# A four-layer conv and attention network: the order of the work within and across the steps of its linear attention passes

## The chip, the cores and the metric

One core of a Trainium2 chip runs the kernel. The metric is the device time of one execution in microseconds (us), taken as the median of several runs. Times within the execution are counted from the start of its span.

## The reference

The input x is 256 images of 256 channels and 7 x 7 positions, float32. Four layers follow, each on a group norm (32 groups of 8 channels) of x, each added to x:

```
x = x + conv1x1(gn(x), weight[unique(labels)]) + bias      # L0: 256 of 42871 rows
x = x + linear_attention(gn(x))                            # L1
x = x + gate(gn(x)) * gn(x)                                # L2
x = x + gamma * softmax_attention(gn(x)) + gn(x)           # L3, per image
```

Layer L1 is the one that the change touches:

```
qkv = conv1x1(z, w_qkv)                      # 256 -> 768 channels
agg = conv1x1_grouped(depthwise5x5(qkv))     # a second set of q, k, v
q, k = relu(q), relu(k);  v = [v, 1]
vk  = einsum('bhds,bhes->bhde', v, k)        # per image and head, 16 x 16
out = einsum('bhde,bhes->bhds', vk, q)
out = out[:-1] / (out[-1] + eps)
y   = batch_norm(conv1x1([out of qkv, out of agg], w_proj))
```

## The kernel before

The kernel has three phases, one after the other: a setup (label look-up, weights), `layer_one_phase` (norms and L0, both attention passes of L1, and the norm of L2's input), and `gate_and_attention_phase` (L2 and L3). The change is in the second phase alone, and its third phase starts when all engines are done with the second.

**Chunks, steps and passes.** The images are cut into 16 chunks of 16. A chunk is eight steps (UN = 8), and a step handles four images of it for one half of the heads. Steps g = 0 to 127 are the first pass (q, k, v from the product with w_qkv); steps 128 to 255 the second (q, k, v from the depthwise result `agg`, by a block-diagonal pointwise product). The loop runs from step -11 to 274, since the work of one step is spread over the following ones: in step g TensorE does the qkv product for g, the q transpose for g-1, the vk product for g-2, the out product for g-3 and the output transpose for g-4. Each engine runs the same loop in its own order, and waits on semaphores where it needs another's result. Each engine works off its own list in the order written.

**One step.** TensorE (`pe_step`): qkv product, first half (`pe_qkv`, L352); q transpose (`pe_q_turn`, L362) or, in the second pass, pointwise products for k, v (L378) and q (L383); qkv product, second half; vk product (`pe_vk`, L393, 16 small ones); out product (`pe_out`, L405, 8); output transpose (`pe_out_turn`, L414). VectorE (`v_step`): k eviction with relu (L493, first pass), masked vk eviction (L500, L504), normalised out (L510, L512, L515). ScalarE (`a_step`): eviction of both qkv halves (`a_raw`, L668), q with relu (`a_q`, L687), v twice, masked by image (`a_v`, L674), in the second pass k and v from PSUM (`a_kv_of_agg`, L681, L674), and the output (`a_out`, L712). q and the output share one PSUM bank (`p_turn`); `p_vk`, `p_out` and `p_dw` are single banks.

**Fills.** The depthwise convolution runs beside the passes in 256 "fills": six products each (`pe_fill`, L427) into `p_dw`, evicted by ScalarE (`a_fill`, L695) before the next fill may start. The first 128 lie in steps 68 to 122, the second 128 in steps 133 to 176, two or three in a step. They need weights (`tw`, SyncE's queue), the qkv result read back from memory (`qd`, four 588 KB loads for 16 fills, then a GpSimd gather), and their result is stored to memory from ScalarE's queue (`a_store_agg`, at the head of the next step) and read back by SyncE as `agg` for the second pass.

**Slots.** Once per chunk come pieces that belong to no step: the group norms of the next chunks ("sum", "stat", "centre", "square", "square_sum", "stat", "var", "root", "scale", once for L0's input with k = 0 and once for L1's with k = 1), the L0 product ("l0" 0 to 3), the output projection ("proj" 0 to 3), the residual, and in the second pass the norm of L2's input ("gate_..."). Two tables, PE_AT and V_AT (L312 to L323), say for TensorE and VectorE in which step of the chunk and in which slot of the step ("a", "b", "c") a piece stands, and for which chunk (the third number: 1 is the next one). ScalarE's pieces stand in `a_step` under conditions on u, the step in the chunk (L768 and L781 to L790). All pieces of TensorE's table write two PSUM banks in turn (`p_g`); piece i waits until VectorE has read piece i-2 (`pg_read`). The first qkv product of a chunk waits for "scale" 1 of that chunk (`scaled[1]`).

**SyncE's queue** (`sp_step`) loads x, stores raw qkv, stores and reloads the partial sums, and issues `tw`, `qd` and `agg` loads, in one order written out by step; it waits on the same semaphores.

Of the kernel before, what the change touches and what calls it, by code (L numbers as in the profile page):

```python
# [192 lines left out]
def layer_one_phase(nc, bass, mybir, ins, W, dram, chunks):  # L193
# [8 lines left out]
    with ctx:  # L202
# [28 lines left out]
        stat = sb("stat", [128, 2, KT * NB])  # L231
# [58 lines left out]
        UN = 8  # L290
# [16 lines left out]
        def fill_in(g, slot):  # L307
# [4 lines left out]
        PE_AT = {(0, "a"): [("stat", 1, 1)], (1, "c"): [("l0", 0, 1)], (2, "a"): [("gate_stat", 0, -2), ("l0", 1, 1)], (2, "b"): [("l0", 2, 1)],  # L312
                 (3, "a"): [("l0", 3, 1)], (5, "c"): [("gate_stat", 1, -2)],
                 (4, "b"): [("stat", 2, 1)], (4, "c"): [("proj", 0, -1)],
                 (6, "a"): [("stat", 3, 1), ("stat", 0, 2)], (6, "b"): [("proj", 1, -1)], (6, "c"): [("proj", 2, -1)],
                 (7, "b"): [("proj", 3, -1)]}
        V_AT = {(0, "a"): [("proj", 3, -2)], (0, "b"): [("var", 0, 1)], (0, "c"): [("gate_sum", 0, -2)],
# [3 lines left out]
                (5, "b"): [("proj", 0, -1), ("sum", 0, 2)], (5, "c"): [("square_sum", 1, 1)],  # L321
                (6, "b"): [("var", 1, 1), ("centre", 0, 2)], (6, "c"): [("proj", 1, -1)],
                (7, "a"): [("scale", 1, 1)], (7, "b"): [("proj", 2, -1)], (7, "c"): [("gate_scale", 0, -2), ("square_sum", 0, 2)]}  # L323
# [137 lines left out]
        def pe_step(pe, g):  # L461
# [13 lines left out]
            pe_slot(pe, g, "a")  # L475
            if 0 <= g - 2 < GT:
                pe_vk(pe, g - 2)
            fill(0)
            if 0 <= g - 3 < GT:
                pe_out(pe, g - 3)  # L480
            pe_slot(pe, g, "b")
            fill(1)
# [165 lines left out]
        def v_step(v, g):  # L648
            if 0 <= g - 1 < GA:
                v_k(v, g - 1)  # L650
            v_slot(v, g, "a")
            if 0 <= g - 2 < GT:
                v_vk(v, g - 2)
            v_slot(v, g, "b")
            if 0 <= g - 3 < GT:
                v_norm_out(v, g - 3)
            v_slot(v, g, "c")
# [90 lines left out]

        def a_step(a, g):
            c, u = g // UN, g % UN  # L750
# [6 lines left out]
            for F in fills.get(g - 1, ()):  # L757
                if F % DB_FILLS == DB_FILLS - 1:
                    a_store_agg(a, F // DB_FILLS)

            G = g - 1
            if 0 <= g < GA:
                a_raw(a, g, 0)
            if 0 <= G < GA:
                a_q(a, G)
            if 0 <= g < GA:
                a_raw(a, g, 1)
            if u == 5 and 0 <= c + 1 < chunks:  # L768
                a_square(a, c + 1, 1)
# [3 lines left out]
            elif GA <= G < GT:  # L773
                a_kv_of_agg(a, G)
                a_q(a, G)
            fill(0)
# [4 lines left out]
            if u == 2 and 0 <= c < chunks:  # L781
                a_residual(a, c)
            if u == 6 and 0 <= c + 2 < chunks:
                a_square(a, c + 2, 0)
            if u == 3 and chunks <= c - 2 < NP2:
                a_gate_square(a, c - 2 - chunks)
            if u == 6 and chunks <= c - 2 < NP2:
                a_gate_root(a, c - 2)
            if u in (0, 6) and 0 <= c + 1 < chunks:
                a_root(a, c + 1, u // 6)  # L790
# [1047 lines left out]
```

## Time and profile before

| | us |
|---|---|
| median of 3 runs (1944.32 to 1945.93) | 1945.72 |
| the profiled execution | 1945.68 |
| its span | 1943.9 |
| TensorE matmul busy | 1711.1 (88%) |
| TensorE weight loads busy | 1160.2 (60%) |
| VectorE busy | 1261.2 (65%) |
| ScalarE busy | 972.4 (50%) |
| GpSimd busy | 312.0 (16%) |
| mean granted TensorE clock | 0.955 |

The rows below are of that one execution. A busy TensorE is not TensorE at its peak, since matmuls are pipelined and their ends are modelled; what a piece of work costs there is better read from one start to the next. In a timeline the number in brackets is the engine's idle time before the instruction, and behind the arrow stands what ended it. A timeline merges neighbouring instructions of one line, and the "x" gives their count. The granted clock is a share of 2.4 GHz; its two levels are 2.4 and 1.2 GHz.

### The profile page before, as it was taken

How to read it: one execution, taken by the hardware profiler on the slowest of the kernel's cores; microseconds unless marked ns; L12 is line 12 of the kernel's file. 1: busy time of each engine (PE TensorE's matmuls, PEld its weight loads, DVE VectorE, ACT ScalarE, POOL GpSimd, SP SyncE). 2: the span in 40 equal slices, each digit the busy share in tenths (PEclk: the TensorE clock that was granted, in tenths of full speed). 3: DMA queues.
4: the chain of work that ended last, by engine and by line, in shares of the span. 5: the costliest groups of instructions: out<-in, count | busy, mean ns of one | idle time of the engine just before them, and what ended most of it. 6: DMA issues, size and time to landing. Idle time of an engine off the chain costs nothing. (4 is left out here: it accounts for less than half of the span.)

```text
span 1943.9 us, 46502 instructions
## 1 busy us (share of the span) xinstructions
PE 1711.1 (88%) x17932; PEld 1160.2 (60%) x17932; DVE 1261.2 (65%) x2759; ACT 972.4 (50%) x2581; POOL 312.0 (16%) x429
## 2 busy tenths in 40 slices
PE   1699999999999999999888888998998549999998
PEld 1355555555655556556666666666666337777776
DVE  4677777777566555654234344678778659999994
ACT  0354545445545454545334444455455226776775
POOL 1000000001111111100211211000000025555553
PEclk9899999999999999999889899999999759999998
DMA  3122222226566576646989898556454031221211
GB/s 108 42 67 84 84 84 84 84 84 184 169 186 206 172 222 196 200 128 192 250 220 273 240 250 238 167 138 158 121 140 117 34 144 36 98 72 68 77 43 51
DMA packets 208824, 267.73 MB, mean 138 GB/s; under 512 B 110872, under 2 KB 162208, under 8 KB 208608
## 3 DMA queue, kind: packets, MB, share of 16 engines
q1 hardware_dynamic: 198208, 225.95, 40.4%
q10 hardware_dynamic: 10240, 38.54, 6.2%
q8 instruction: 146, 2.39, 0.5%
q14 instruction: 70, 0.57, 0.1%
q0 software_dynamic: 160, 0.26, 0.1%
HBM read 149.11 MB, written 115.61 MB: 136 GB/s over the span
## 5 line engine op out<-in xcount | busy, mean ns | idle before, releaser
L500 DVE TENSOR_TENSOR vk<-p_vk,mask_vo 128x512 f32<-128x512 f32 x256 | 176.5, 689 | 458.9 <-PE p_vk L393 458.9
L835 POOL COPY q<-qd 98x768 f32<-98x768 f32 x128 | 111.7, 911 | 1055.9 <-DMA qd<-qkv_scratch 799.3
L427 PE MATMUL p_dw<-tw,q 98*64 98x98 f32 x3072 | 194.2, 262 | 71.2 <-ACT agg_out L695 44.2
L668 ACT ACTIVATE half_b<-p_qkv 98x384 f32<-98x384 f32 x256 | 134.0, 523 | 239.4 <-PE p_qkv L352 231.1
L695 ACT ACTIVATE agg_out<-p_dw 128x294 f32<-128x294 f32 x256 | 106.6, 417 | 240.1 <-PE p_dw L427 214.7
L427 PEld LDWEIGHTS p_dw<-tw,q 98*64 98x64 f32 x3072 | 144.8, 140 | 133.9 <-issue 54.9
L453 PE MATMUL p_g<-o,w_proj 128*128 128x392 f32 x512 | 201.9, 518 | 3.4 <-DVE var L556 2.9
L352 PE MATMUL p_qkv<-w_qkv,half_a 128*98 128x384 f32 x512 | 191.8, 498 | 6.7 <-DVE half_a L572 6.7
L352 PE MATMUL p_qkv<-w_qkv,z_odd 128*98 128x384 f32 x512 | 190.3, 494 | 1.8 <-DVE z_odd L572 1.8
L405 PE MATMUL p_out<-vk,qr 128*49 128x136 f32 x2048 | 170.5, 287 | 8.1 <-DVE oN L515 5.0
L712 ACT ACTIVATE o<-p_turn 128x196 f32<-128x196 f32 x256 | 85.2, 333 | 166.4 <-PE p_turn L414 165.5
L414 PE MATMUL p_turn<-ident,oN 128*128 128x128 f32 x512 | 111.0, 300 | 19.2 <-ACT qr L687 17.4
L405 PEld LDWEIGHTS p_out<-vk,qr 128*49 128x49 f32 x2048 | 110.0, 125 | 24.0 <-issue 9.9
L393 PEld LDWEIGHTS p_vk<-vT,kT 98*32 98x32 f32 x4096 | 70.8, 108 | 88.4 <-issue 84.0
L1388 PE MATMUL p_b<-wv,zg 128*98 128x256 f32 x512 | 120.8, 385 | 2.6 <-ACT hh L1502 2.6
L674 ACT ACTIVATE vT<-half_b,image_of 98x256 f32<-98x256 f32 x256 | 122.9, 531 | 0.0
L453 PEld LDWEIGHTS p_g<-o,w_proj 128*128 128x128 f32 x512 | 89.4, 194 | 54.8 <-issue 13.6
L393 PE MATMUL p_vk<-vT,kT 98*32 98x66 f32 x4096 | 112.7, 226 | 3.3 <-DVE vk L504 3.2
L515 DVE TENSOR_TENSOR oN<-p_out,rden 128x256 f32<-128x256 f32 x256 | 108.7, 424 | 8.8
L352 PEld LDWEIGHTS p_qkv<-w_qkv,half_a 128*98 128x98 f32 x512 | 80.4, 173 | 56.6 <-issue 46.1
L352 PEld LDWEIGHTS p_qkv<-w_qkv,z_odd 128*98 128x98 f32 x512 | 79.8, 171 | 50.9 <-issue 45.2
L674 ACT ACTIVATE vT<-p_qkv,image_of 98x256 f32<-98x256 f32 x256 | 106.7, 473 | 0.0
(214 smaller groups left out, 3108.8 us busy)
## 6 DMA issues: line engine op xcount, KB each, us to landing
qkv_scratch<-half_b SPq DMA_DIRECT2D x32, 1176.0 KB
qd<-qkv_scratch SPq DMA_DIRECT2D x64, 588.0 KB
agg_scratch<-agg_out ACTq DMA_DIRECT2D x128, 294.0 KB, 5.7
tw<-in_w_toep SPq DMA_DIRECT2D x256, 110.2 KB
half_a<-agg_scratch SPq DMA_DIRECT2D x48, 392.0 KB, 6.6
half_b<-agg_scratch SPq DMA_DIRECT2D x48, 392.0 KB, 6.7
half_a<-in_x SPq DMA_DIRECT2D x16, 784.0 KB, 4.7
x_scratch<-xb SPq DMA_DIRECT2D x16, 784.0 KB, 3.9
```

The lines of the kernel that those rows point to most:

```text
L352: mm = pe.matmul(p_qkv[r][0:PR, 0:QKV], z[c % 2][:, t, PR * w:PR * w + PR], W["w_qkv"][:, t, QKV * e:QKV * e + QKV], start=(t == 0), stop= ...
L393: mm = pe.matmul(p_vk[32 * c:32 * c + 32, 2 * VC * pr:2 * VC * pr + 2 * VC], kT[:, G % 2, pr, 32 * c:32 * c + 32], vT[:, G % 2, pr, :, c, ...
L405: mm = pe.matmul(out_of[64 * i:64 * i + S, pr, 0:VO], qr[:, G % 4, at:at + S], vk[:, G % 2, pr, i, :], start=True, stop=True)
L414: mm = pe.transpose(turned_of[:, pr, 0:128], oN[:, G % 2, pr, :], W["ident"][:, :])
L427: mm = pe.matmul(p_dw[NP * cp:NP * cp + NP, PR * s:PR * s + PR], q2[:, U % Q2, DB_CH * cp + 3 * (f % DB_FILLS) + s, :, :].rearrange("r w q ...
L453: mm = pe.matmul(bank[:, 0:HALF], W["w_proj"][:, q0 + e, 128 * m:128 * m + 128], o[:, n % 2, e, HALF * h:HALF * h + HALF], start=(e == 0), ...
L500: v.tensor_tensor(dst[:, :, 0:128].rearrange("p k (c n) -> p k c n", c=HC), src[:, :, 0:2 * D].unsqueeze(2).to_broadcast([128, 4, HC, 2 * D]),
L515: v.tensor_tensor(oN[:, G % 2, :, :].rearrange("p r (h d) -> p r h d", h=8), out_of[:, :, 0:128].rearrange("p r (h d) -> p r h d", h=8), r ...
L668: a.activation(raw[:, e, g % 4, :, r], p_qkv[r][0:PR, 0:QKV], ACT.Copy).then_inc(raw_ev, 1)
L674: a.activation(vT[:, G % 2, :, i, :, 0:2 * D], src.rearrange("r q (c n) -> r q c n", c=HC), ACT.Copy, scale=W["image_of"][:, i:i + 1]).the ...
L835: g.tensor_copy(q2[:, U % Q2, DB_CH * cp:DB_CH * cp + DB_CH, :, :].rearrange("r n w q -> r w n q"), qd[:, :, at:at + DB_CH, :]).then_inc(q ...
L1388: mm = pe.matmul(p_b[0:PR, n % 2, C * q:C * q + C], two_images(zg[it % Z3S][:, t, :], 2 * n + q), wv[:, t, :], start=(t == 0), stop=(t == ...
```

## The change

PE_AT and V_AT get new places, and a third table, A_AT, takes over ScalarE's conditions. VectorE gets a slot "s" at the head of its step. ScalarE gets four slots: "s" at the head (after the stores of the last step's fills), "p" after the qkv evictions, "w" after v, "z" at the end. In ScalarE's step the q eviction moves to the front, in both passes, and the first fill's eviction moves ahead of v (and of k and v in the second pass). In TensorE's step the first fill moves from behind vk to in front of it, and the second from behind slot "b" to in front of it. No piece of work is added or taken away.

```diff
--- before.py
+++ after.py
@@ -309,18 +309,19 @@
             mine = fills.get(g, [])
             return mine[slot] if slot < len(mine) else None
 
-        PE_AT = {(0, "a"): [("stat", 1, 1)], (1, "c"): [("l0", 0, 1)], (2, "a"): [("gate_stat", 0, -2), ("l0", 1, 1)], (2, "b"): [("l0", 2, 1)],
-                 (3, "a"): [("l0", 3, 1)], (5, "c"): [("gate_stat", 1, -2)],
-                 (4, "b"): [("stat", 2, 1)], (4, "c"): [("proj", 0, -1)],
-                 (6, "a"): [("stat", 3, 1), ("stat", 0, 2)], (6, "b"): [("proj", 1, -1)], (6, "c"): [("proj", 2, -1)],
-                 (7, "b"): [("proj", 3, -1)]}
-        V_AT = {(0, "a"): [("proj", 3, -2)], (0, "b"): [("var", 0, 1)], (0, "c"): [("gate_sum", 0, -2)],
-                (2, "c"): [("gate_centre", 0, -2)], (6, "a"): [("gate_var", 0, -2)], (1, "a"): [("scale", 0, 1)],
-                (2, "a"): [("l0", 0, 1)], (2, "b"): [("l0", 1, 1)], (3, "a"): [("l0", 2, 1)],
-                (3, "c"): [("l0", 3, 1), ("sum", 1, 1)], (4, "c"): [("gate_square_sum", 0, -2), ("centre", 1, 1)],
-                (5, "b"): [("proj", 0, -1), ("sum", 0, 2)], (5, "c"): [("square_sum", 1, 1)],
-                (6, "b"): [("var", 1, 1), ("centre", 0, 2)], (6, "c"): [("proj", 1, -1)],
-                (7, "a"): [("scale", 1, 1)], (7, "b"): [("proj", 2, -1)], (7, "c"): [("gate_scale", 0, -2), ("square_sum", 0, 2)]}
+        PE_AT = {(0, "b"): [("stat", 1, 1)], (1, "b"): [("gate_stat", 0, -2)], (2, "b"): [("l0", 0, 1), ("l0", 1, 1)],
+                 (3, "a"): [("l0", 2, 1)], (3, "b"): [("l0", 3, 1)], (4, "b"): [("stat", 2, 1)], (4, "c"): [("proj", 0, -1)],
+                 (6, "a"): [("stat", 3, 1), ("gate_stat", 1, -2)], (6, "b"): [("stat", 0, 2), ("proj", 1, -1)],
+                 (7, "a"): [("proj", 2, -1)], (7, "b"): [("proj", 3, -1)]}
+        V_AT = {(0, "a"): [("proj", 3, -2), ("square_sum", 0, 1), ("gate_sum", 0, -2)], (0, "b"): [("var", 0, 1)],
+                (0, "c"): [("scale", 0, 1)], (2, "c"): [("l0", 0, 1)], (3, "a"): [("l0", 1, 1)], (3, "b"): [("l0", 2, 1)],
+                (4, "a"): [("l0", 3, 1), ("sum", 1, 1)], (4, "b"): [("centre", 1, 1)], (4, "s"): [("gate_centre", 0, -2)],
+                (5, "a"): [("square_sum", 1, 1), ("gate_square_sum", 0, -2)], (5, "c"): [("proj", 0, -1), ("gate_var", 0, -2)],
+                (5, "s"): [("sum", 0, 2)], (6, "a"): [("var", 1, 1)], (6, "b"): [("gate_scale", 0, -2)],
+                (6, "c"): [("centre", 0, 2), ("proj", 1, -1), ("scale", 1, 1)], (7, "b"): [("proj", 2, -1)]}
+
+        A_AT = {(0, "z"): [("root", 0, 1)], (3, "s"): [("residual", 0, 0)], (5, "s"): [("square", 1, 1), ("gate_square", 0, -2)],
+                (6, "p"): [("gate_root", 0, -2)], (6, "z"): [("root", 1, 1)], (7, "w"): [("square", 0, 2)]}
 
         def due(table, g, slot):
 
@@ -473,13 +474,13 @@
             if 0 <= g < GA:
                 pe_qkv(pe, g, 1)
             pe_slot(pe, g, "a")
+            fill(0)
             if 0 <= g - 2 < GT:
                 pe_vk(pe, g - 2)
-            fill(0)
             if 0 <= g - 3 < GT:
                 pe_out(pe, g - 3)
+            fill(1)
             pe_slot(pe, g, "b")
-            fill(1)
             if 0 <= g - 4 < GT:
                 pe_out_turn(pe, g - 4)
             pe_slot(pe, g, "c")
@@ -646,6 +647,7 @@
                     v_group(v, what, n, k)
 
         def v_step(v, g):
+            v_slot(v, g, "s")
             if 0 <= g - 1 < GA:
                 v_k(v, g - 1)
             v_slot(v, g, "a")
@@ -746,8 +748,21 @@
                 a.activation(xb[:, P % 2, m, :], xa[P % 2][:, m, :], ACT.Identity,
                              bias=W["bn_shift"][:, m:m + 1]).then_inc(xb_ok, 1)
 
+        def a_slot(a, g, slot):
+            for what, k, ahead in A_AT.get((g % UN, slot), ()):
+                n = g // UN + ahead
+                if what in ("gate_square", "gate_root"):
+                    if chunks <= n < NP2:
+                        (a_gate_square(a, n - chunks) if what == "gate_square" else a_gate_root(a, n))
+                elif 0 <= n < chunks:
+                    if what == "square":
+                        a_square(a, n, k)
+                    elif what == "root":
+                        a_root(a, n, k)
+                    else:
+                        a_residual(a, n)
+
         def a_step(a, g):
-            c, u = g // UN, g % UN
 
             def fill(slot):
                 F = fill_in(g, slot)
@@ -757,37 +772,28 @@
             for F in fills.get(g - 1, ()):
                 if F % DB_FILLS == DB_FILLS - 1:
                     a_store_agg(a, F // DB_FILLS)
+            a_slot(a, g, "s")
 
             G = g - 1
+            if 0 <= G < GT:
+                a_q(a, G)
             if 0 <= g < GA:
                 a_raw(a, g, 0)
-            if 0 <= G < GA:
-                a_q(a, G)
             if 0 <= g < GA:
                 a_raw(a, g, 1)
-            if u == 5 and 0 <= c + 1 < chunks:
-                a_square(a, c + 1, 1)
+            a_slot(a, g, "p")
+            fill(0)
             if 0 <= G < GA:
                 a.wait_ge(raw_ev, 2 * G + 2)
                 a_v(a, G, raw[:, G % UN // 4, G % 4, 256:384, :].rearrange("r n q -> r q n"))
             elif GA <= G < GT:
                 a_kv_of_agg(a, G)
-                a_q(a, G)
-            fill(0)
+            a_slot(a, g, "w")
             fill(1)
             if 0 <= g - 4 < GT:
                 a_out(a, g - 4)
             fill(2)
-            if u == 2 and 0 <= c < chunks:
-                a_residual(a, c)
-            if u == 6 and 0 <= c + 2 < chunks:
-                a_square(a, c + 2, 0)
-            if u == 3 and chunks <= c - 2 < NP2:
-                a_gate_square(a, c - 2 - chunks)
-            if u == 6 and chunks <= c - 2 < NP2:
-                a_gate_root(a, c - 2)
-            if u in (0, 6) and 0 <= c + 1 < chunks:
-                a_root(a, c + 1, u // 6)
+            a_slot(a, g, "z")
 
 
         def sp_load_x(sp, n):
```

## Rows read from the trace of the kernel before

**Rows 1.** Windows of stages A to D: length, engines' busy us, granted clock, DMA share, GB/s.

```profile
111.20:446.70 335.50, 320.19 (x2297) 183.26 (x2298) 241.22 (x536) 166.19 (x377) 0.00 (x0) 0.98 0.23 83
499.90:868.50 368.60, 350.08 (x3313) 217.76 (x3311) 208.30 (x453) 182.94 (x435) 46.84 (x52) 0.98 0.63 185
912.40:1226.10 313.70, 263.12 (x3345) 197.51 (x3345) 123.85 (x314) 133.53 (x372) 53.82 (x64) 0.91 0.91 242
1226.10:1518.80 292.70, 266.63 (x3107) 199.29 (x3106) 224.55 (x567) 148.31 (x422) 0.00 (x0) 1.00 0.51 135
```

**Rows 2.** TensorE's groups in A, B, C, D: busy us, mean ns, idle before, releasers.

```profile
L438 PE MATMUL p_g<-stat,mask 128*128 128x32 f32 x56 | 9.3, 268 | 8.9 <-DVE stat L553 8.9
...
L427 PE MATMUL p_dw<-tw,q 98*64 98x98 f32 x1346 | 82.7, 257 | 18.5 <-ACT agg_out L695 16.5
...
L427 PE MATMUL p_dw<-tw,q 98*64 98x98 f32 x1512 | 98.6, 268 | 49.7 <-ACT agg_out L695 24.9 <-DMA tw<-in_w_toep 15.7 <-POOL q L835 5.7
...
L414 PE MATMUL p_turn<-ident,oN 128*128 128x128 f32 x160 | 32.8, 286 | 17.1 <-ACT qr L687 15.8 <-DVE oN L515 1.2
```

**Rows 3.** Timeline of A, steps 52 to 54: start us, us, what, idle before.

```profile
379.52 1.79 DVE L548 TENSOR_TENSOR z_odd<-half_a,mean 128x1568 f32<-128x1568 f32 x1
...
380.06 1.45 PE L352 MATMUL p_qkv<-w_qkv,half_a 128*98 128x384 f32 x4
...
384.18 1.45 PE L352 MATMUL p_qkv<-w_qkv,half_a 128*98 128x384 f32 x4
...
387.20 1.77 DVE L553 TENSOR_REDUCE stat<-sq 128x32 f32<-128x1568 f32 x1
...
389.12 0.60 PE L438 MATMUL p_g<-stat,mask 128*128 128x32 f32 x4 [1.23 <-DVE stat L553]
...
394.06 1.45 PE L352 MATMUL p_qkv<-w_qkv,half_a 128*98 128x384 f32 x4
```

**Rows 4.** Windows of two such steps, one of A and one of B.

```profile
335.50:346.90 11.40, 9.25 (x50) 5.05 (x49) 9.31 (x18) 5.00 (x11) 0.00 (x0) 0.85 0.00 0
604.90:611.80 6.90, 6.90 (x53) 4.40 (x54) 3.59 (x8) 3.23 (x8) 0.00 (x0) 0.75 0.14 39
```

**Rows 5.** Timeline of D, four steps of one chunk.

```profile
1349.08 0.67 PE L405 MATMUL p_out<-vk,qr 128*49 128x136 f32 x8 [0.39 <-ACT qr L687]
...
1349.68 0.44 PE L414 MATMUL p_turn<-ident,oN 128*128 128x128 f32 x2
...
1353.17 1.04 PE L378 MATMUL p_qkv<-pwbd,half_a 128*98 128x128 f32 x8
...
1354.84 0.67 PE L405 MATMUL p_out<-vk,qr 128*49 128x136 f32 x8
...
1355.72 0.41 PE L414 MATMUL p_turn<-ident,oN 128*128 128x128 f32 x2 [0.21 <-ACT qr L687]
...
1355.97 1.04 PE L378 MATMUL p_qkv<-pwbd,half_a 128*98 128x128 f32 x8
...
1359.27 0.41 PE L414 MATMUL p_turn<-ident,oN 128*128 128x128 f32 x2 [0.96 <-ACT qr L687]
...
1360.84 1.04 PE L378 MATMUL p_qkv<-pwbd,half_a 128*98 128x128 f32 x8
```

**Rows 6.** Timeline ahead of step 0.

```profile
64.21 1.51 ACT L723 ACTIVATE sq<-half_a 128x1568 f32<-128x1568 f32 x1 [5.11 <-DVE half_a L548]
...
68.78 4.64 PE L352 MATMUL p_qkv<-w_qkv,half_a 128*98 128x384 f32 x8 [6.66 <-DVE half_a L572]
```

**Rows 7.** Timeline of B, step 85.

```profile
601.32 0.73 PE L427 MATMUL p_dw<-tw,q 98*64 98x98 f32 x12
...
601.46 1.50 ACT L723 ACTIVATE sq<-z_odd 128x1568 f32<-128x1568 f32 x1
...
604.14 0.73 PE L427 MATMUL p_dw<-tw,q 98*64 98x98 f32 x12 [1.63 <-ACT agg_out L695]
```

**Rows 8.** Waits in C: who waited for whom, us in total, times, longest.

```profile
ACT agg_out L695 <- DMA agg_scratch<-agg_out: 24.7, 10, 4.9
```

## Prediction

> **What bounds the kernel now.** I read the windows by stage first. Step numbers g run from 0 (68.8 us) to 255; eight steps are a chunk. Stage A is steps 8 to 63 (no fills), B the six chunks 72 to 119 (first half of the fills), C steps 128 to 175 (second half), D steps 176 to 255. TensorE is busy in 320.2 of 335.5 us of A, 350.1 of 368.6 of B, 263.1 of 313.7 of C, 266.6 of 292.7 of D [rows 1]. The reader is to see that only C has a second resource near its end: the DMA share is 0.91 there, against 0.23, 0.63 and 0.51.
>
> Then TensorE's groups, for what ends its idle time [rows 2]. In A it is the statistic product, behind VectorE's sum of squares (8.9 us). In B and C it is the depthwise fill, behind ScalarE's eviction of the fill before it (16.5 and 24.9) and in C behind loads too (15.7 and 5.7). In D it is the output transpose, behind ScalarE's eviction of q (15.8).
>
> Then the timeline at those places. In A a plain step takes 384.18 - 380.06 = 4.12 us, but step 54 takes 394.06 - 384.18 = 9.88 [rows 3]. It is the step with ("stat", 3), and the chain behind it shows: the centring starts at 379.52, the sum of squares only at 387.20, the product at 389.12. Every second such step is longer still, 11.40, and its granted clock is 0.85, so part of it runs at the lower of the two levels (1.2 GHz) [rows 4].
>
> **A and the first chunk.** A chunk of A averages 335.5 / 7 = 47.93. What it needs: eight plain steps (8 x 4.12 = 33.0), eight l0 and proj products, and four statistic products at about 0.2 (0.8 in all). A product is 1.32: output transpose and product together take 1360.84 - 1359.27 = 1.57, and the transpose alone 1355.97 - 1355.72 = 0.25 [rows 5]. So 33.0 + 10.6 + 0.8 = 44.4.
> The change takes the step-6 stall away if the chain from centre to ("stat", 3) comes in time. I walked it through for one chunk, with the start of TensorE's step 4 as zero and durations of these timelines. ("sum", 1) ends near 3.1, the centring (now in "b") runs 4.5 to 6.2, ScalarE's square (now the first thing of its step 5) 6.4 to 7.9. VectorE first does ("sum", 0), which hides the square, then the sum of squares, 9.0 to 10.7. TensorE comes to ("stat", 3) at 12.5, so it waits for nothing: 1.8 us to spare.
> What is late next is the scaling of z, which the first product of the next chunk waits for. VectorE has centre, proj 1 and scale in one run (5.2 us) after step 6; it ends at 20.1, and TensorE wants it at 22.2. Then come square sum 0 and ("stat", 1), ready at 25.0, wanted at 26.1.
> The waits added: VectorE stands at scale for ScalarE's root at the very end of steps 0 and 6, with the k eviction queued behind, which TensorE wants a step later. ScalarE's square, or the residual, stands ahead of the q and qkv evictions; the output eviction that the q transpose of step 6 waits for ends at 10.4, TensorE wants it at 11.0. Taking q before the first qkv half costs nothing: the second half waits for its product anyway.
> With all of it hidden: 7 x (47.93 - 44.4) = 24.7, of which the lower clock is some 4.6 (three steps, 1.5 each, by 11.40 against 9.88). I take 25. Bounds: TensorE's plain idle time, 335.5 - 320.2 = 15.3, and 25.
> A page speaks against the larger bound if busy time is taken at its word: only 15.3 us are idle. The Trainium skill, Perfetto Trace Analysis, section Identifying the Most-Contended Engine, calls matmul busy time a poor measure of the distance to the roof, since pipelined instructions look otherwise in a trace. By busy time A would give 15, by the step lengths 25.
> The first chunk has a step 6 of its own (stall 1.8 by the same reading). Ahead of step 0 the root no longer stands behind a square of 1.51 that waits for its own centring; TensorE waits there until 68.78 [rows 6]. Root beside centring instead of after it saves 1.7. Together -3.5 (0 to -3.5).
>
> **B.** A chunk takes 368.6 / 6 = 61.43. A fill is 82.7 us over 1346 / 12 = 112 fills, 0.74 [rows 2]; 18.6 fills a chunk make 13.7, and with 44.4 that is 58.1. Where the 3.3 over it lie is seen in step 85: the first fill goes at 601.32, ScalarE takes a square of 1.50 at 601.46 and then v, and the second fill waits 1.63 until 604.14 [rows 7]; the next step begins at a clock of 0.75 [rows 4]. The change helps twice: fill 0 is evicted ahead of v, with vk and out between fill 0 and fill 1, and the square stands ahead of the step. Against it: the third fill now waits for fill 1's eviction behind v, some 0.3 in about one step a chunk, and the fill stands between other neighbours (unseen; 0 to 0.1 a step by the two fills beside out here). I leave 0.6 a chunk: 58.7, 6 x 2.7 = 16, and 2 for the chunk with fills that begins at step 64. B: -18 (0 to -22). The loads have 0.37 of their share free there, which covers the faster pace.
>
> **C.** TensorE waits for loads, and ScalarE's evictions for the stores of agg (24.7) [rows 8]. Where a queue's landing ends the wait, another order of the same work gains nothing. In a step without such waits the sum of the pieces stays the same within 0.1: v and k now stand between the evictions of fill 0 and fill 1, where before they stood ahead of both. I take -2, from +5 to -12. The partial loads on SP now wait for a centring two steps later, with weight and agg loads queued behind it; those are wanted by the next chunk, over ten us later.
>
> **D.** A plain step is 1355.97 - 1353.17 = 2.80. In it out to transpose takes 1355.72 - 1354.84 = 0.88, of which TensorE is seen to wait 0.21 for q's eviction; where q is early it takes 1349.68 - 1349.08 = 0.60 [rows 5]. The change evicts q before k and v: 2.52 a step. The wait behind the gate's square, 0.96 in step 4 of each chunk [rows 5], goes too, since q now follows the square directly. The next ring is q, k, v, out on ScalarE and back to the q product: about 2.4, just under 2.52.
> A chunk then needs 8 x 2.52 + 4 x 1.32 + 0.3 = 25.7, against 292.7 / 10 = 29.27. VectorE is busy 224.6 / 10 = 22.5 of that [rows 1], and now has the gate's centring, both sums, scaling and all four proj evictions in one bunch from step 4 to step 8: about 18.4 us of work in 18.2 us of TensorE's. Walked through, the normalised output comes 0.1 to 0.3 before TensorE wants it at three places; the variance's wait for ("gate_stat", 1) costs nothing, since the next vk product comes right after that one. ScalarE's root waits for that variance ahead of k and v, about 1 us, wanted a step later. So little to spare that I take 26.5: 10 x 2.8 = -28 (bounds -12, with VectorE late in the whole bunch, and -33).
>
> **Tail.** Gate root and scale of the last chunks come before proj 1 instead of after it; about -0.5, within 1 of zero.
>
> **Sum.** -3.5 - 25 - 18 - 2 - 28 - 0.5 = -77 from the profiled execution's own 1945.68 (span 1943.9 and 1.8 around it), which is the median of the runs, 1945.72, within 0.04. Forecast 1868.
>
> **The rivals.**
> *VectorE's bunch decides and B's gain is small.* For it: the margins of 0.1 to 0.3 in D. Against: VectorE is busy in only 22.5 of the 29.3 us of a chunk now [rows 1]. D gives 12, B 5, the rest as above: 1945.7 - 3.5 - 25 - 5 - 12 = 1900. Chance 0.18.
> *Loads do not bind C.* If the DMA share only looks full and order decides, C comes down by TensorE's idle time, 313.7 - 263.1 = 50.6 [rows 1], instead of 2: 1868 + 2 - 50.6 = 1819. Against it: the waits that end with a landing [rows 8]. Chance 0.05.
> The Trainium skill, Perfetto Trace Analysis, sections Engine Utilization and Identifying the Most-Contended Engine, has HBM throughput as the measure for DMA, not the engines' occupancy, against 358 GB/s a core; C moves 242, two thirds [rows 1], and by that rule C is not bound by its bytes.
> *Same-step handoffs hold VectorE up (slower).* Scale now waits for a root of the same ScalarE step, the sum of squares for a square of the same step. VectorE goes in order, so a handoff that costs a whole plain step stops it four times a chunk in A (241.2 / 7 = 34.5 busy, plus 4 x 4.12 = 51, against 47.9: +21) and three times in D (22.5 + 3 x 2.52 = 30.0 against 29.3: +7); B and C pay some 10 for the step-6 scaling: 1984. It decides once VectorE's waits go beyond 13.4 us a chunk in A and 6.8 in D. Against it: by the walk each handoff costs 0 to 0.4. Chance 0.05.
> *Nothing happens*: the stalls move one step on and stay as long. Then 1945 within 0.2%, which is about what a measurement of this kernel can tell from no change. For it nothing but the same products; chance 0.03.
>
> **How the numbers follow.** The forecast has 0.69, its own range 1855 to 1885. The range for eight times in ten reaches toward the first rival and, by the -12 in C and full D, down: 1852 to 1902. Faster takes forecast and two rivals: 0.92; same 0.03; slower 0.05.
>
> **What would show it.** In the profile after, step 6 of a chunk of A near 7 us, with no wait on the sum of squares, and no half-clock stretch in A or B; a chunk of A near 44.4, of B near 58.7, of D near 26.5, with no idle time of the output transpose behind q. C should keep its 314 us and its DMA share. A first product of a chunk waiting for z scaled, or out waiting for the normalised output, would make the forecast wrong on the high side; a C under 300 on the low side.

## The result: 1840.9 us, below the stated range

The changed kernel takes 1840.93 us (median of 4 runs, 1838.34 to 1847.87), the kernel before 1945.51 beside it (1944.32 to 1945.93): a ratio of 0.9467, 95% interval 0.9441 to 0.9493. The forecast was 1868 with a range of 1852 to 1902, so the direction was right and the gain was 105 us instead of 77. The profiled execution took 1838.97 (span 1837.2).

The windows of the four stages after, columns as in [rows 1]: length, engines' busy us (TensorE, its weight loads, VectorE, ScalarE, GpSimd), granted clock, DMA share, GB/s.

```profile
107.50:419.10 311.60, 311.58 (x2297) 180.91 (x2297) 242.83 (x538) 168.94 (x379) 0.00 (x0) 1.00 0.26 90
469.90:808.30 338.40, 336.76 (x3313) 216.87 (x3311) 208.68 (x453) 190.99 (x435) 48.52 (x52) 1.00 0.68 201
851.10:1153.40 302.30, 260.42 (x3345) 199.13 (x3345) 122.89 (x318) 134.09 (x372) 54.09 (x64) 0.92 0.95 250
1153.40:1416.00 262.60, 262.55 (x3107) 198.28 (x3106) 226.18 (x570) 150.55 (x422) 0.00 (x0) 1.00 0.56 153
```

The reader is to see that TensorE is busy from end to end of A, B and D, at the full clock: no half-clock stretch is left there. Only C still has idle time, 41.9 us. Set against the terms of the sum, in us (steps timed from TensorE's first product of each):

| stretch | before | after | change | forecast |
|---|---|---|---|---|
| up to step 8 | 111.16 | 107.51 | -3.7 | -3.5 |
| A, steps 8 to 63 | 335.51 | 311.58 | -23.9 | -25 |
| steps 64 to 71 and B, 72 to 119 | 421.83 | 389.19 | -32.6 | -18 |
| C with the steps ahead, 120 to 175 | 357.57 | 345.09 | -12.5 | -2 |
| D, 176 to 255 | 292.68 | 262.56 | -30.1 | -28 |
| step 256 to the third phase | 39.4 | 35.9 | -3.5 | -0.5 |

TensorE's groups after, in A, B, C and D; columns as in [rows 2]:

```profile
L439 PE MATMUL p_g<-stat,mask 128*128 128x32 f32 x56 | 10.7, 273 | 0.0
...
L428 PE MATMUL p_dw<-tw,q 98*64 98x98 f32 x1346 | 79.4, 251 | 1.6 <-ACT agg_out L697 1.0
...
L428 PE MATMUL p_dw<-tw,q 98*64 98x98 f32 x1512 | 97.1, 266 | 40.9 <-ACT agg_out L697 20.9 <-DMA tw<-in_w_toep 13.2 <-POOL q L841 5.6
...
L415 PE MATMUL p_turn<-ident,oN 128*128 128x128 f32 x160 | 33.7, 292 | 0.1
```

The waits on the sum of squares in A (8.9 in [rows 2]) and on q in D (15.8) are gone, and of that on the fill's eviction in B (16.5) 1.0 is left. In C the fill waits as it did (20.9 and 13.2 against 24.9 and 15.7).

The chain of A in the timeline, one chunk (start, us, what):

```profile
352.17 1.45 PE L353 MATMUL p_qkv<-w_qkv,half_a 128*98 128x384 f32 x4
...
356.69 1.79 DVE L549 TENSOR_TENSOR z_odd<-half_a,mean 128x1568 f32<-128x1568 f32 x1
...
358.51 1.51 ACT L725 ACTIVATE sq<-z_odd 128x1568 f32<-128x1568 f32 x1 [1.47 <-DVE z_odd L549]
...
361.12 1.78 DVE L554 TENSOR_REDUCE stat<-sq 128x32 f32<-128x1568 f32 x1
...
364.73 0.30 PE L439 MATMUL p_g<-stat,mask 128*128 128x32 f32 x2
```

Step 4 begins at 352.17. Counted from there the centring runs 4.5 to 6.3, the square 6.3 to 7.9, the sum of squares 9.0 to 10.7, and the product comes at 12.6: the walk had 4.5 to 6.2, 6.4 to 7.9, 9.0 to 10.7 and 12.5. Compare [rows 3], where centring and sum of squares lay 7.7 us apart.

B, step 85 of the changed kernel, against the same step in [rows 7]:

```profile
561.84 1.51 ACT L725 ACTIVATE sq<-z_odd 128x1568 f32<-128x1568 f32 x1 [1.71 <-DVE z_odd L549]
...
563.80 0.73 PE L428 MATMUL p_dw<-tw,q 98*64 98x98 f32 x12
...
564.45 0.44 PE L394 MATMUL p_vk<-vT,kT 98*32 98x66 f32 x16
564.57 0.42 ACT L697 ACTIVATE agg_out<-p_dw 128x294 f32<-128x294 f32 x1
564.88 1.05 ACT L676 ACTIVATE vT<-half_b,image_of 98x256 f32<-98x256 f32 x2
565.21 0.60 PEld L428 LDWEIGHTS p_dw<-tw,q 98*64 98x64 f32 x12
565.32 0.68 PE L428 MATMUL p_dw<-tw,q 98*64 98x98 f32 x12
```

The square is over before the first fill starts, that fill is evicted at once (564.57 to 564.99), and the second one starts at 565.32 without a bracket, so it did not wait. From the first fill's start to that of vk it is 564.45 - 563.80 = 0.65, though the fill counts as busy for 0.73: its modelled end lies behind the start of vk.

D, plain steps; compare [rows 5]:

```profile
1344.65 0.67 PE L406 MATMUL p_out<-vk,qr 128*49 128x136 f32 x8
1345.25 0.44 PE L415 MATMUL p_turn<-ident,oN 128*128 128x128 f32 x2
1345.53 1.04 PE L379 MATMUL p_qkv<-pwbd,half_b 128*98 128x128 f32 x8
...
1348.07 1.04 PE L379 MATMUL p_qkv<-pwbd,half_b 128*98 128x128 f32 x8
```

A plain step takes 1348.07 - 1345.53 = 2.54 (forecast 2.52, before 2.80), and from out to transpose 0.60.

### The profile page after: what moved, and what is told of

It is laid out like the page before. It is cut to its first block and busy times, and to the rows that moved or that the text cites. A ratio compares the mean times of both kernels' runs of the same rounds, so it can differ in the third digit from the quotient of the medians.

```text
span 1837.2 us, 46502 instructions
## 1 busy us (share of the span) xinstructions
PE 1681.9 (92%) x17932; PEld 1157.2 (63%) x17932; DVE 1260.1 (69%) x2759; ACT 986.6 (54%) x2581; POOL 313.8 (17%) x429
## 5 line engine op out<-in xcount | busy, mean ns | idle before, releaser
L428 PE MATMUL p_dw<-tw,q 98*64 98x98 f32 x3072 | 189.0, 258 | 42.5 <-ACT agg_out L697 21.9
L689 ACT ACTIVATE qr<-p_turn 128x196 f32<-128x196 f32 x256 | 84.8, 331 | 245.3 <-PE p_turn L384 119.5
L454 PE MATMUL p_g<-o,w_proj 128*128 128x392 f32 x512 | 197.2, 508 | 1.8 <-DVE xb L590 1.2
L670 ACT ACTIVATE half_b<-p_qkv 98x384 f32<-98x384 f32 x256 | 133.2, 526 | 58.7 <-PE p_qkv L353 58.1
L676 ACT ACTIVATE vT<-half_b,image_of 98x256 f32<-98x256 f32 x256 | 126.8, 550 | 0.0
L406 PEld LDWEIGHTS p_out<-vk,qr 128*49 128x49 f32 x2048 | 104.3, 124 | 25.9 <-issue 2.0
```

The lines of the kernel that those rows point to most:

```text
L406: mm = pe.matmul(out_of[64 * i:64 * i + S, pr, 0:VO], qr[:, G % 4, at:at + S], vk[:, G % 2, pr, i, :], start=True, stop=True)
L428: mm = pe.matmul(p_dw[NP * cp:NP * cp + NP, PR * s:PR * s + PR], q2[:, U % Q2, DB_CH * cp + 3 * (f % DB_FILLS) + s, :, :].rearrange("r w q ...
L454: mm = pe.matmul(bank[:, 0:HALF], W["w_proj"][:, q0 + e, 128 * m:128 * m + 128], o[:, n % 2, e, HALF * h:HALF * h + HALF], start=(e == 0), ...
L670: a.activation(raw[:, e, g % 4, :, r], p_qkv[r][0:PR, 0:QKV], ACT.Copy).then_inc(raw_ev, 1)
L676: a.activation(vT[:, G % 2, :, i, :, 0:2 * D], src.rearrange("r q (c n) -> r q c n", c=HC), ACT.Copy, scale=W["image_of"][:, i:i + 1]).the ...
```

## The experiments

Each is read by the stages of one profiled execution. "C" below is steps 136 to 176 (272.1 us before, 260.2 after), without the stretch at step 133 where the fills start.

**1. q alone.** The kernel before with:

```diff
+            if 0 <= G < GT:
+                a_q(a, G)
             if 0 <= g < GA:
                 a_raw(a, g, 0)
-            if 0 <= G < GA:
-                a_q(a, G)
...
                 a_kv_of_agg(a, G)
-                a_q(a, G)
```

> The kernel before, with q's eviction first in ScalarE's step and nothing else. Theory (the edits work apart from each other: the tables give stage A, q gives the plain steps of D, the tables and the fills share B): a plain step of D falls from 2.80 to about 2.52, and the wait behind the gate's square goes, so D falls by 22 to 30 of the 30.1 that the whole change gave; A and B stay within 3, C falls by 2 to 8; about 1915 in all. Rival (D's gain comes from the new places of the gate's pieces): D falls by less than 10, and the time stays above 1930.

Measured: 1925.9. D fell by 13.8, A by 1.9, B by 2.9; C did not fall (272.4). The theory had the plain step right (2.55) and D's sum wrong; the rival's 10 was passed as well. In D the wait on q is gone, but another one has grown. TensorE's group there, in the kernel before and in this one:

```profile
L405 PE MATMUL p_out<-vk,qr 128*49 128x136 f32 x640 | 53.7, 288 | 7.0 <-DVE oN L515 3.9 <-ACT qr L687 3.1
```

```profile
L405 PE MATMUL p_out<-vk,qr 128*49 128x136 f32 x640 | 53.7, 287 | 8.8 <-DVE oN L515 8.7
```

With q early, TensorE reaches the out product before VectorE has normalised the last one (`oN`), because VectorE's old table has gate pieces in the way (3.9 us of such waits before, 8.7 now): step 1 of a chunk went from 3.29 up to 3.55, steps 6 and 7 stayed at 5.29 and 3.91.

**2. The moves of the fills alone.** The kernel before with TensorE's and ScalarE's fills moved:

```diff
@@ pe_step
+            fill(0)
             if 0 <= g - 2 < GT:
                 pe_vk(pe, g - 2)
-            fill(0)
             if 0 <= g - 3 < GT:
                 pe_out(pe, g - 3)
+            fill(1)
             pe_slot(pe, g, "b")
-            fill(1)
@@ a_step
+            fill(0)
             if 0 <= G < GA:
                 a.wait_ge(raw_ev, 2 * G + 2)
                 a_v(...)
             elif GA <= G < GT:
...
-            fill(0)
```

> The kernel before, with the places of the fills on TensorE and of the first fill's eviction on ScalarE as after, and nothing else. Theory (a pair of fills in a step costs 1.2 instead of 1.6 us, because the eviction that the second one waits for is now over in time): B falls by 12 to 18, its three-microsecond stalls and half-clock stretches in step 5 of a chunk stay, C falls by 3 to 9, A and D stay within 1; about 1925. Rival (B's whole gain is the square that no longer stands ahead of the fills' evictions, and the fill itself costs what it did): B and C fall by less than 5 together, 1940 or more.

Measured: 1923.3. B fell by 23.2, more than the theory's 12 to 18, and the half-clock stretches that were to stay in B are gone; A and D stayed within 0.7; C fell by 1.9, which the last experiment shows to be within its scatter. So the fills' places alone are worth more in B than the forecast had for the whole change there.

**3. The tables alone.** The changed kernel with q and the fills back at their old places (the two diffs above, reversed).

> The changed kernel with q's eviction and the fills put back to their old places, so that only the new tables remain. Theory: A and the head fall by all that the change gave there (24 and 3.5), B by 12 to 18 (no half-clock stretch is left in it), C by 0 to 3, D by 2 to 8, the tail by 3; about 1893. Rival for B (square's place is all): B falls by 26 or more. Rival for D (tables are all): D falls by 20 or more.

Measured: 1878.8. A fell by 23.9, the head by 4.1, the tail by 3.7, B by 15.7, as the theory had it; D by 16.1, between theory and rival. In D the wait for q is most of what is left:

```profile
L415 PE MATMUL p_turn<-ident,oN 128*128 128x128 f32 x160 | 32.3, 283 | 11.3 <-ACT qr L689 10.5 <-DVE oN L516 0.9
```

So in D the two edits add up (13.8 + 16.1 = 29.9 of 30.1): each takes away one engine's lateness. In B they don't (15.7 + 23.2 = 38.9 of 30.2): either edit alone already takes away the half-clock stretches and more than half of the fill's wait (18.5 before, 8.8 with the tables, 5.8 with the fills).

The other way round, the changed kernel with only q's eviction put back took 1858.0, where 1863 to 1870 had been expected. D came to 276.7 and C to 267.5, inside the 276 to 277 and 266 to 272 expected; A stayed at 311.6, and B came to 337.5, just under the 338 to 342. The rival (D below 268, since the new tables hide q's wait) is out: in D the wait is back.

```profile
L415 PE MATMUL p_turn<-ident,oN 128*128 128x128 f32 x160 | 32.2, 283 | 11.6 <-ACT qr L689 11.6
```

**4 and 5. Which engine's fill?** The kernel before with only the first half of diff 2 (TensorE), and with only the second (ScalarE).

> The kernel before, with only TensorE's two fills moved (the first ahead of vk, the second ahead of the slot behind out); ScalarE still evicts the first fill behind v. Theory: the second fill comes no later than before and its eviction is still held up by v, so TensorE waits as long as it did: B falls by 0 to 6 of the 23.2 that the moves on both engines gave; about 1940 to 1946. Rival (what helps is vk and out between the two fills on TensorE): B falls by 15 or more, 1930 or less.

> The kernel before, with only the first fill's eviction moved ahead of v (and of k and v in the second pass) on ScalarE. Theory: v stands on the way of nothing that TensorE wants soon, while the second fill waits for this eviction, so B falls by 12 to 23 of the 23.2; about 1925 to 1933. Rival (TensorE issues the first fill too late for its eviction to come early: ScalarE then stands at it, and v and the next step are late): B falls by less than 8, 1938 or more.

Measured: B fell by 3.0 with TensorE's move and by 17.8 with ScalarE's (1940.8 and 1929.5 in all): both theories held. The depthwise group and the window of B, for TensorE's move, ScalarE's, and both:

```profile
L427 PE MATMUL p_dw<-tw,q 98*64 98x98 f32 x1348 | 82.2, 256 | 16.7 <-ACT agg_out L695 15.8
...
502.50:868.20 365.70, 349.05 (x3315) 219.11 (x3311) 207.88 (x455) 183.84 (x435) 49.08 (x52) 0.98 0.64 186
```

```profile
L427 PE MATMUL p_dw<-tw,q 98*64 98x98 f32 x1346 | 81.6, 254 | 8.8 <-ACT agg_out L695 6.2
...
497.60:848.50 350.90, 342.07 (x3313) 213.51 (x3311) 210.90 (x455) 184.99 (x435) 47.88 (x52) 1.00 0.65 194
```

```profile
L427 PE MATMUL p_dw<-tw,q 98*64 98x98 f32 x1346 | 79.7, 252 | 5.8 <-ACT agg_out L695 5.3
...
501.70:847.10 345.40, 337.88 (x3312) 216.85 (x3310) 207.72 (x455) 188.84 (x435) 49.73 (x52) 1.00 0.67 197
```

The reader is to see two things beside the length. The wait falls from 18.5 [rows 2] to 8.8 by ScalarE's move alone, and with it the clock goes from 0.98 to 1.00: behind none of the waits that are left did it fall. So TensorE's busy time falls too, from 350.1 [rows 1] to 342.1, and with both moves to 337.9, although it does the same work.

**6. The square late.** The changed kernel with one entry of A_AT moved:

```diff
-                (5, "s"): [("square", 1, 1), ("gate_square", 0, -2)]
+                (5, "s"): [("gate_square", 0, -2)], (5, "p"): [("square", 1, 1)]
```

> The changed kernel with ScalarE's square of a chunk's second norm moved from the head of step 5 to behind the evictions of q and qkv of that step. Theory (in A the statistic product has 1.8 us to spare, and the square comes some 2.9 us later; VectorE's sum of squares then ends about when TensorE wants it; in B the square of 1.5 us stands ahead of the first fill's eviction again, which the second fill waits for): A loses 0 to 7 us over its seven chunks, B loses 6 to 14, C and D stay within 2; about 1848 to 1862. Rival (neither margin is there: the stall of the kernel before comes back): A loses 15 or more, with half-clock stretches, and the time is above 1865. Rival (the place does not matter): all stages within 2, below 1845.

Measured: 1860.2; A rose by 6.2 (0.88 in each chunk, in step 6), B by 9.8, D by 0.0, all as the theory had it. C rose by 6.9, which it did not have; the last experiment deals with that. In A the price has another place than the theory named. The timeline of one chunk:

```profile
364.75 1.50 ACT L725 ACTIVATE sq<-z_odd 128x1568 f32<-128x1568 f32 x1
366.15 0.93 ACT L676 ACTIVATE vT<-half_b,image_of 98x256 f32<-98x256 f32 x2
366.28 1.79 DVE L554 TENSOR_REDUCE stat<-sq 128x32 f32<-128x1568 f32 x1 [1.55 <-ACT sq L725]
366.98 0.32 ACT L714 ACTIVATE o<-p_turn 128x196 f32<-128x196 f32 x1
...
367.44 0.45 PE L363 MATMUL p_turn<-ident,half_b 98*128 98x98 f32 x2 [0.51 <-ACT o L714]
```

The sum of squares ends at 368.07, and the product for it is wanted at 369.02, so the statistic is still in time. Counted from the start of step 4 (355.70) it ends at 12.4, against 10.7 in the changed kernel. What is late is the output's eviction, queued behind square and v: the q transpose waits for it. In B step 5 of a chunk went from 5.37 to 6.36 where nothing else differed. The other 4.2 of B's 9.8 were lost in steps 99 and 100, where the residual stood on ScalarE for 4.3 us until a store had landed; whether the square's place has to do with that is not shown.

**7 to 9. C without its loads.** In the second half of the fills, weight loads of one row instead of 49, and for 7 and 8 also an eighth of the later loads of the depthwise input; 9 has the weights alone:

```diff
-                for p0, p1 in ((0, S - 1), (S - 1, S)):
+                for p0, p1 in (((0, S - 1), (S - 1, S)) if SB < FILLS // SB_FILLS else ((0, 1), (1, 2))):
...
-            sp.dma_start(qd[:, w0:w1, :, :], qt[h][:, w0:w1, QB_CH * qb:QB_CH * qb + QB_CH, :])...
+            nc_ = QB_CH if h == 0 or qb == 0 else QB_CH // 8
+            sp.dma_start(qd[:, w0:w1, 0:nc_, :], qt[h][:, w0:w1, QB_CH * qb:QB_CH * qb + nc_, :])...
```

> The kernel before, in the second half of the fills, with one row instead of 49 of each load of weights and with an eighth of the later loads of the depthwise input; the fills then work on old data, everything else is done. Theory (loads bind C): steps 136 to 176 fall from 272 to about 235 (five chunks of 29.1 and 23.3 fills of 0.77), B and D stay. Rival (order and gathers bind C): they stay above 260.

> The changed kernel with the same loads left out of the second half of the fills. Theory (loads bind C): steps 136 to 176 fall from 260 to about 213 (five chunks of 26.1 and 23.3 fills of 0.7), so that the change is worth some 22 us there once no load binds, twice the 12 that it gave. Rival (order and gathers bind C): they stay above 250.

> The changed kernel with only the weight loads of the second half of the fills cut to one row of 49; the loads of the depthwise input are whole. Theory (both kinds of load bind steps 136 to 176, by their bytes: some 14 MB of weights and 16 MB of input): these steps fall by 15 to 25 of the 41 us that cutting both gave. Rival (input and gather alone bind): by less than 8. Rival (weights alone bind): by more than 33.

Windows of C (columns as above): the kernel before, whole and with both loads cut; then the changed kernel, whole, with both cut, and with the weights cut.

```profile
954.00:1226.10 272.10, 227.43 (x2943) 170.96 (x2941) 108.90 (x269) 117.19 (x325) 45.48 (x54) 0.92 0.90 239
```

```profile
954.40:1185.40 231.00, 214.79 (x2943) 160.60 (x2940) 112.22 (x269) 116.11 (x325) 47.58 (x53) 0.99 0.66 171
```

```profile
893.20:1153.40 260.20, 224.93 (x2945) 172.31 (x2941) 108.00 (x273) 117.46 (x325) 46.19 (x55) 0.93 0.93 250
```

```profile
890.90:1110.00 219.10, 211.92 (x2943) 163.50 (x2941) 107.75 (x273) 117.89 (x325) 44.57 (x52) 0.99 0.68 181
```

```profile
887.30:1130.40 243.10, 220.99 (x2943) 169.17 (x2941) 110.53 (x273) 117.51 (x325) 48.02 (x56) 0.94 0.80 217
```

Loads bind C: without them it fell by 41 in both kernels (272.1 to 231.0, 260.2 to 219.1), with the weights alone cut by 17.1. Some 13 of the 41 are TensorE's busy time at a higher clock (227.4 to 214.8 us, 0.92 to 0.99). The rival of order and gathers is out. The theory's second number missed: without loads the change is worth 231.0 - 219.1 = 11.9, not 22. That part is order: a step without a wait for loads takes 4.97 before and 4.75 after, with loads and without them. It takes 4.97 with the tables alone, 4.94 with the fills alone and 4.94 in the changed kernel with q put back, so that the early q gives nearly all of the 0.22; but with q alone, the fills in their old places, it takes 5.17.

**10 and 11. The fills of the second half spread wider.** The changed kernel with

```diff
-        FILL_RANGE = ((GA // 2 + 4, GA - 6), (GA + 5, GA + 48))
+        FILL_RANGE = ((GA // 2 + 4, GA - 6), (GA + 5, GA + 55))
```

and, for 11, (GA + 8, GA + 55).

> The changed kernel with the second half of the fills spread over steps 133 to 183 instead of 133 to 176. Theory (the loads of weights and of the depthwise input bind steps 133 to 176, whose DMA share is 0.95, while the steps behind them have 0.56): a seventh of these loads moves to where the queue has room, and steps 136 to 256 come down by 10 to 30 us from 522.7; 1811 to 1831. Rival (it is the order of evictions and gathers that holds the fills up, not the loads): the fills cost the same wherever they stand, the sum of the stages stays within 5 us, 1836 to 1846.

> The changed kernel with the second half of the fills in steps 136 to 183: like the longer spread (133 to 183, 1825 us), but three steps later at its head. Theory (the 10 us that the first fill waits for its first load, with nothing behind it on TensorE, are now filled by three steps of other work): 4 to 10 us less than the longer spread, 1815 to 1821. Rival (with a DMA share of 0.99 the loads set the end of this stage wherever it begins): within 3 us of the longer spread, 1822 to 1828.

Measured: 1825.29 with the wider spread, ratio 0.9371 to the kernel before (0.9340 to 0.9402, 4 runs), which beats the changed kernel (its interval begins at 0.9441). Windows of steps 136 to 176 and 176 to 256:

```profile
890.30:1122.10 231.80, 204.82 (x2738) 159.16 (x2737) 107.02 (x272) 111.27 (x308) 44.38 (x54) 0.95 0.99 263
1122.10:1397.50 275.40, 274.31 (x3322) 207.89 (x3321) 227.10 (x570) 157.46 (x440) 1.91 (x3) 1.00 0.60 163
```

C fell by 28.3 and D, which has taken up a seventh of the fills, rose by 12.8: -15.5, inside the theory's 10 to 30. Starting three steps later took 1831.70 (ratio 0.9407, 0.9380 to 0.9434), 6.4 above the wider spread, where the theory had 4 to 10 below and the rival within 3. The theory is out; the intervals of the two ratios overlap, so the rival is not. The first fill of the wider spread (step 133), and the first and two later fills of the later start (steps 136 and 139):

```profile
872.25 1.25 PE L428 MATMUL p_dw<-tw,q 98*64 98x98 f32 x12 [7.22 <-POOL q L841]
```

```profile
877.10 0.73 PE L428 MATMUL p_dw<-tw,q 98*64 98x98 f32 x12
...
894.63 1.25 PE L428 MATMUL p_dw<-tw,q 98*64 98x98 f32 x12 [2.52 <-ACT agg_out L697]
...
901.99 1.25 PE L428 MATMUL p_dw<-tw,q 98*64 98x98 f32 x12 [5.49 <-DMA tw<-in_w_toep]
```

The three steps ahead did hide the wait at the first fill, as the theory had it, but the wait came back three steps further on, for an eviction and for weights: step 139 took 14.05, about what step 133 takes in the wider spread (14.26). Steps 128 to 184 took 325.6 instead of 312.2, but these two executions are the slowest of four (1835.25) and the fastest of four (1821.23).

**12 and 13. How far C repeats.** Both kernels once more, unchanged, since experiment 6 had moved C by 6.9 with none of its work changed there.

> The changed kernel as it is, once more, to see how much the length of steps 136 to 176 differs between two executions of the same code. Theory (the loads come in bursts, and where one falls against the steps differs from run to run): A, B and D repeat within 1 us, steps 136 to 176 lie somewhere in 255 to 268. Rival (the stage repeats, and the 6.9 us that moving the square added there are an effect of the square): 260.2 within 1.

> The kernel before as it is, once more. Theory: A, B and D repeat within 1 us, steps 136 to 176 lie in 266 to 278, and so stay above the changed kernel's by 5 us or more. Rival (the change gave nothing in this stage): the two kernels' lengths overlap.

Windows of C, the changed kernel and the kernel before:

```profile
895.00:1165.90 270.90, 230.18 (x2943) 176.57 (x2941) 108.38 (x273) 117.77 (x325) 46.60 (x56) 0.90 0.89 242
```

```profile
956.70:1226.80 270.10, 233.81 (x2941) 175.64 (x2940) 108.73 (x269) 117.02 (x325) 45.99 (x55) 0.89 0.89 241
```

A and D repeated within 0.6, B within 2.4 (the changed kernel had one half-clock stretch there the second time). C did not: 270.9 against 260.2 for the changed kernel (3 us over the theory's upper end), 270.1 against 272.1 for the kernel before. The two kernels overlap. The plain steps of the changed kernel were 4.75 both times; it is the long steps, where a load is awaited, that grew (11.1 to 12.5, 12.0 to 14.0, 8.8 to 11.4; one fell, 13.1 to 10.3). So of the 11.9 that the first pair of traces shows in C, most is scatter or is given back at the next load, and how much remains on average is open.

## Why the prediction was right in direction and too small

**A and the head: right, for the reason given.** A gained 23.9 of 25, all by the tables (experiment 3); a chunk took 44.50 against 44.4, though step 6 in it came to 5.85 where the sign had been 7. Ahead of step 0 the first product comes 4.6 us after its centring instead of 6.4, as the root now runs beside it. The rule of the Trainium skill quoted there (Perfetto Trace Analysis, Identifying the Most-Contended Engine: matmul busy time says little about the distance to the roof) decided rightly: by busy time A could give 15.3, and it gave 23.9. Not all of the 8.6 between them is pipelining: the three chunks with a half-clock stretch took 48.7 to 49.4 us and the others 47.1 to 47.2, so that some 5 are the clock. The margin of 1.8 at the statistic is also borne out by experiment 6: the sum of squares came 1.6 us later and left the statistic in time.

**B: the term that failed is "a fill is 82.7 us over 112 fills, 0.74".** A chunk of B came to 56.4, not 58.7. By the difference of chunks with and without fills, 56.4 - 44.5 = 11.9, a fill costs 11.9 / 18.6 = 0.64. The 0.74 was busy time, the very measure that I had set aside for A in the paragraph before. After, it is still 79.4 / 112 = 0.71 where the fill costs 0.64, because a fill counts as busy beyond the start of the next block (0.73 against 0.65 in the step shown above); the remaining 0.03 went with the old places of the fills (82.2 and 81.6 us with one engine's fills moved, 79.7 with both). The trace before had the price already. Behind the first fill of step 85, which starts at 601.32 and counts for 0.73 [rows 7], out starts 0.56 later:

```profile
601.88 0.63 PE L405 MATMUL p_out<-vk,qr 128*49 128x136 f32 x8
```

Over 111 fills of B the mean from a fill's start to the start of the next block is 0.62 before and 0.64 after. So a fill costs what it did, and the waits at fills, with the clock behind them, were a larger part of a chunk than the prediction took them for (61.4 - 44.4 - 18.6 x 0.62 = 5.5 and not 3.3). In figures: (13.7 - 11.9) x 6 = 11 for the price, and 0.6 x 6 = 3.6 for waits that I left in and that did not remain (1.6 us in all of B): 14.4 of the 14.6 missed. The bound of -22 fell with it. Of the 30.2 that B gained, 16.9 are idle time (368.6 - 350.1 before, 338.4 - 336.8 after) and 13.3 busy time; the 6.9 us behind the wait of step 85 in the kernel before, at a clock of 0.75 [rows 4], lost 1.7 to the clock alone, and there were five such stretches in B, so by this estimate some 8.6 of the 13.3 are the clock (the five chunks with one took 61.1 to 62.4 us, the one without 60.1).

**C: the sentence "the sum of the pieces stays the same within 0.1" failed.** The plain step lost 0.22, which over forty steps is 9, and 11.9 where no loads are in the way (experiments 7 and 8). The prediction weighed only the fills against v and k there; what shortened the step is q's early eviction, and only with the fills moved too. The other half of that paragraph stands: loads bind C, at 41 us, and a second execution of the changed kernel gave nearly the whole gain back at its loads. Against the -2 forecast, the profiled execution shows -11.4, and its repeat -0.8 (312.9 against 313.7), or +1.4 against the repeat of the kernel before (311.5). So the terms differ in weight: B's 14.6 take the forecast from 1868 to 1854, D and the tail to about 1850, and the rest, to 1839, is C, which repeats only in part.

The Trainium skill's measure that gave the second rival (Perfetto Trace Analysis, Engine Utilization and Identifying the Most-Contended Engine: HBM throughput and not the engines' occupancy; 358 GB/s a core) by itself would leave C a third of its rate free at 239 to 250 GB/s. Here the measurement decides for the occupancy: with the share at 0.9 the loads cost 41 us, and the wider spread moved no more than 263 GB/s at a share of 0.99.

**D: right in sum, by two edits and not one.** Nine of the ten chunks took 26.09 and the first 27.72, against 26.5 forecast and 25.7 needed by the sum. The forecast put nearly all of it down to q: 8 x 0.28 and the gate's square. q alone gave 13.8. The other 16.1 came from the three tables, without which the normalised output becomes the next wait (experiment 1). That the sum held although its working named one of the two is in part luck.

**Tail: -3.5 instead of -0.5,** by the tables (-3.7 in experiment 3); the last chunks' gate pieces, not priced step by step.

**The rivals.** VectorE's bunch does not decide: TensorE is busy in 262.55 of D's 262.60. Handoffs within a step cost nothing visible. "Loads do not bind C" is refuted by experiments 7 to 9.

## What to carry to other kernels

Price a piece of work by the difference of two stretches, one with it and one without, from start to start; blocks that count as busy overlap, and waits lower the clock of the work behind them, so idle time is no upper bound for what a new order can give (A gave 23.9 with 15.3 idle, B 30.2 with 18.5). When an eviction stands between two uses of one bank, put it ahead of everything on its engine that nobody wants yet; that one line gave 17.8 us. In a stage that waits for loads, spread the work that needs them over steps with room on the queue before reordering it, and take each kernel's profile more than once before crediting a few us there.

## What was not expected of the hardware

In the changed kernel two stages that TensorE binds repeated to 0.1 us (A: 311.58 both times, D: 262.56 and 262.54), and the one that loads bind differed by 10.7 us between two executions of the same code, with the granted clock 0.93 in the shorter and 0.90 in the longer one.

In steps 136 to 176 of the changed kernel 34625 of 64046 packets are under 512 B. By the trace a packet of 392 B took 31 ns there in the mean, one of 768 B 52 ns and one of 4704 B 214 ns: some 12.6, 15 and 22 bytes per ns. The Trainium skill, DMA: Bandwidth & Descriptors, section Specifications, names 512 B as the least size for the full rate. The trace agrees for the packets of 392 B and not for those of 768 B. Many slow small packets fit a share of 0.99 at 263 GB/s, but no run here changed the size of a load's packets alone.
